# Two DMA issuers for the second tile's rows, and two number reads moved ahead of a loop

## The edit

For the second tile (tile 1), SyncE issues the four transfers of half 0 and the three small ones, and GpSimd the four of half 1, which count up a semaphore of their own, `in_half`. GpSimd issues them right after it has signalled that all scatters landed, and ahead of its paddings. VectorE waits for `in_half` for that half, and from the third tile on for a count of `in_xs[1]` that is smaller by one tile. SyncE waits for both before its paddings. Apart from this, VectorE and ScalarE read the two numbers whose sum is the last tile's index (`last`) ahead of the loop over the last expert's further tiles, where they stood behind it.

```diff
@@ SyncE
-            def load_rows(row, t):
+            def load_rows(row, t, halves=range(KC)):
                 if not isinstance(t, int) or t > 0:
                     sp.wait_ge(xs_free, t + 1)
                 src = xs[bass.ds(row, LR), 0:D].rearrange("(b p) (k a j) -> k a p b j", p=Q, k=KC, j=Q)
-                for k in range(KC):
+                for k in halves:
                     for a in range(QUADS):
                         sp.dma_start(xs_t[a * Q:(a + 1) * Q, k, :, :], src[k, a]).then_inc(in_xs[k], 16)
...
             sp.wait_ge(rows_there, 1)
             sp.wait_ge(tab_done, 1)
-            load_rows(TR, 1)
-
-            for k in range(KC):
-                sp.wait_ge(in_xs[k], 2 * QUADS * 16)
+            load_rows(TR, 1, range(1))
+
+            sp.wait_ge(in_xs[0], 2 * QUADS * 16)
+            sp.wait_ge(in_half, QUADS * 16)
             sp.wait_ge(in_meta, 2 * CH * 16)
@@ GpSimd
             pool.sem_inc(rows_there, 1)
+            pool.wait_ge(xs_free, 2)
+            src = xs[TR:TR + LR, 0:D].rearrange("(b p) (k a j) -> k a p b j", p=Q, k=KC, j=Q)
+            for a in range(QUADS):
+                pool.dma_start(xs_t[a * Q:(a + 1) * Q, 1, :, :], src[1, a]).then_inc(in_half, 16)
@@ ScalarE (the same on VectorE)
-            expert_rest(7)
             last = act.value_load(before_i[0:1, NE - 1:NE], min_val=0, max_val=MAX_TILES) + \
                 act.value_load(n_i[0:1, NE - 1:NE], min_val=MIN_TILES, max_val=EXPERT_TILES)
+            expert_rest(7)
@@ VectorE
             def turn(t, k):
-                dve.wait_ge(in_xs[k], QUADS * 16 * t + QUADS * 16)
+                if k == 0 or isinstance(t, int) and t == 0:
+                    dve.wait_ge(in_xs[k], QUADS * 16 * t + QUADS * 16)
+                elif isinstance(t, int) and t == 1:
+                    dve.wait_ge(in_half, QUADS * 16)
+                else:
+                    dve.wait_ge(in_xs[k], QUADS * 16 * t)
```

More of the change, by code:

```diff
@@ L211, in moe_block @@
         in_xs = [sem(f"in_xs{k}") for k in range(KC)]
+        in_half = sem("in_half")
         in_meta = sem("in_meta")
@@ L1546, in _ @@
             expert_first(NE - 1, 1, split=False)
-            expert_rest(NE - 1)
             last = dve.value_load(before_i[0:1, NE - 1:NE], min_val=0, max_val=MAX_TILES) + \
                 dve.value_load(n_i[0:1, NE - 1:NE], min_val=MIN_TILES, max_val=EXPERT_TILES)
+            expert_rest(NE - 1)
             y_back(last + 1)
```

## The computation

```python
x = x + tanh(g_xattn) * mha(layernorm(x), ctx, ctx, mask)      # 16 heads, 77 keys
x_flat = layernorm(x).reshape(-1, 256)
top_v, top_i = top_k(x_flat @ gate_w.T, 2)
combine = einsum('tk,tke->et', softmax(top_v), one_hot(top_i, 8))
for e in range(8):                                               # FI = 1024
    hidden = silu(x_flat @ wg[e].T) * (x_flat @ wu[e].T)
    acc += combine[e][:, None] * (hidden @ wd[e].T)
x = x + tanh(g_ffn) * acc
```

## Baseline

| | |
|---|---|
| time, median of 3 runs | 521.29 us (520.26 to 521.98) |
| profiled execution, its own time | 522.45 us |
| its span | 520.8 us |
| TensorE (PE) busy | 468.9 us, 90% |
| VectorE (DVE) busy | 335.6 us, 64% |
| ScalarE (ACT) busy | 264.8 us, 51% |
| GpSimd (POOL) busy | 205.2 us, 39% |
| mean granted TensorE clock | 0.974 |

### Its profile

How to read it: one execution, slowest core, us unless ns; L and a number is a source line. 1 busy time by engine, 2 the same in 40 slices (tenths; PEclk the granted TensorE clock), 3 DMA queues, 4 the chain that set the end, 5 groups by cost and what they waited for, 6 DMA issues and landing times.

```text
span 520.8 us, 11137 instructions
## 1 busy us (share of the span) xinstructions
PE 468.9 (90%) x3340; PEld 431.5 (83%) x3341; DVE 335.6 (64%) x856; ACT 264.8 (51%) x586; POOL 205.2 (39%) x207
## 2 busy tenths in 40 slices
PE   0998989999999488999999999999999999999970
PEld 0565777787888388989999999999999999999960
DVE  4785776785877477458468468469468469454450
ACT  2544576565665464455356456456456356443430
POOL 6396545558777563123033033033133132132033
PEclk9999999999999689999999999999999999999995
DMA  8940000008111525956435435435535531331221
GB/s 276 340 138 1 1 0 2 2 11 321 75 42 53 138 103 138 331 69 178 111 45 172 115 45 169 112 44 169 116 44 169 118 41 12 37 36 20 32 24 16
DMA packets 64129, 50.34 MB, mean 97 GB/s; under 512 B 50304, under 2 KB 58368, under 8 KB 60768
## 3 DMA queue, kind: packets, MB, share of 16 engines
q1 hardware_dynamic: 53872, 22.91, 17.7%
q0 software_dynamic: 7488, 10.35, 10.5%
q10 hardware_dynamic: 2736, 16.68, 9.3%
HBM read 33.82 MB, written 16.62 MB: 97 GB/s over the span
## 4 chain that ended last, share of the span: by engine, by line
PE 47%; DVE 3%; DMA 3%; issue 3%; SPq 3%; POOL 1%; ACT 1%; DVEq 0%; POOLq 0%; ACTq 0%
PE ps L1078 31%; PE ps L1088 14%; PE ps L1101 2%; SPq L361 2%; DVE w_lo L1505 1%; DMA xs_t<-xs 1%; POOL xs L504 1%; DMA xs<-pad_rows 1%; POOL out L589 1%; DMA xs<-big,slot 1%; DVE ht L1484 1%; DMA meta_t<-xs 1%; DVE y L1498 1%; ACT sg L766 0%; ACT xt L757 0%
## 5 line engine op out<-in xcount | busy, mean ns | idle before, releaser
L1078 PE MATMUL ps<-xt,w_hi 128*128 128x282 f32 x1024 | 196.7, 296 | 6.0 <-ACT xt L757 2.2
L589 POOL DMA_INDIRECT out<-y,idx x48 | 74.4, 1551 | 228.5 <-DVE y L1498 220.7
L1078 PEld LDWEIGHTS ps<-xt,w_hi 128*128 128x128 f32 x1024 | 155.2, 191 | 8.6 <-ACT xt L757 3.2
L1088 PE MATMUL ps<-ht,w_hi 128*128 128x282 f32 x512 | 118.9, 293 | 0.8 <-DVE ht L1484 0.8
L1078 PE MATMUL ps<-xt,w_lo 128*128 128x282 f32 x512 | 108.7, 294 | 0.0
L1479 DVE TENSOR_TENSOR hid<-sg,ps 128x282 f32<-128x282 f32 x128 | 57.3, 447 | 65.5 <-ACT sg L766 64.0
L766 ACT ACTIVATE sg<-ps 128x282 f32<-128x282 f32 x128 | 52.0, 407 | 87.3 <-PE ps L1078 85.5
L1088 PEld LDWEIGHTS ps<-ht,w_hi 128*128 128x128 f32 x512 | 88.3, 189 | 1.5 <-DVE ht L1484 1.5
L1484 DVE TENSOR_TENSOR ht<-hid,ht 128x282 fp32r<-128x282 f32 x128 | 57.7, 451 | 38.5 <-ACT ht L770 36.4
L1078 PEld LDWEIGHTS ps<-xt,w_lo 128*128 128x128 f32 x512 | 82.4, 190 | 0.0
L770 ACT CAST ht<-hid 128x282 fp32r<-128x282 f32 x128 | 54.9, 429 | 45.2 <-DVE hid L1479 45.1
(11 more groups left out here) (163 smaller groups left out, 580.7 us busy)
## 6 DMA issues: line engine op xcount, KB each, us to landing
w_raw<-in_wg_t ACTq DMA_DIRECT2D x5, 1024.0 KB, 4.8
w_raw<-in_wu_t ACTq DMA_DIRECT2D x5, 1024.0 KB, 4.8
w_raw<-in_wd_t ACTq DMA_DIRECT2D x5, 1024.0 KB
xs_t<-xs SPq DMA_DIRECT2D x136, 36.0 KB, 2.2
xs<-pad_rows SPq DMA_DIRECT2D x12, 297.0 KB, 8.7
w_raw<-in_wg_t SPq DMA_DIRECT2D x3, 1024.0 KB, 7.4
w_raw<-in_wu_t SPq DMA_DIRECT2D x3, 1024.0 KB, 10.9
w_raw<-in_wd_t SPq DMA_DIRECT2D x3, 1024.0 KB
```

The lines of the kernel that those rows point to most:

```text
L589: pool.indirect_dma_start(out_rows, bass.IndirectOffsetOnAxis(ap=idx[0:TC, c:c + 1], axis=0), y[0:TC, c, :], None, bounds_check=NTOK - 1, ...
L1078: mm = pe.matmul(ps[2 * (i % 2) + m][:, 0:TR], lhsT=w[:, m, k * FI + i * P:k * FI + (i + 1) * P], rhs=xt[:, part, k, :], start=(k == 0 and ...
L1088: mm = pe.matmul(ps[4 + c][:, 0:TR], lhsT=w[:, 2, j * D + c * P:j * D + (c + 1) * P], rhs=ht[:, part, j, :], start=(j == 0 and part == 0 a ...
```

## On the chip

The edit hardly moved the run time (+0.33%).

| | before | after |
|---|---|---|
| time, median of 14 runs each | 522.34 us (520.26 to 523.04) | 523.70 us (522.35 to 526.81) |
| ratio to before, 95% interval | | 1.0033 (1.0018 to 1.0048) |
| span of the profiled execution | 520.8 us | 522.2 us |
| TensorE busy | 468.9 us | 470.4 us |
| mean granted TensorE clock | 0.974 | 0.973 |

The account below looks back on a forecast made before the run. The prediction took TensorE to set the pace, waiting for rows around the second tile. It summed 1.1 us at the third tile's landing and 0.37 us at the end to about 1.5 us: 521.3 to 519.8 us, range 518.4 to 521.4.

Parts of the forecast that it names:

- The first half of the sum: Second tile's load: four issues fewer on SyncE, about 1.8 us; small transfers land near 204.2 us, GpSimd's last 204.6, 1.4 ahead.
- The late end: GpSimd's fourth issue starts by 202.5 us at latest, from issues 0.63 us busy or 1.62 us apart; landing by 205.5 us.
- The step that failed: Third tile's rows: of the 1.4 us lead, about 1.1 us remains at their landing, behind queued weights and later GpSimd paddings.
- The strongest way to the other side: GpSimd's slow issues and late paddings meeting weights land the third tile's rows 2 us later, near 523 us; slower given 0.08.
- The end: Last result's copy: with the reads earlier, VectorE starts together with ScalarE at 503.99 us instead of 504.36 us, 0.37 us less.

## Review

### Why the prediction was wrong

The kernel was forecast to become 1.5 us faster (519.8 us, range 518.4 to 521.4 us). It became slower: 523.70 us, a ratio to before of 1.0033 (1.0018 to 1.0048). The forecast started from 521.3 us, the median of three runs; over 14 runs the kernel before took 522.34 us, so 1.0 us of the distance between forecast and result is the starting point.

**Main cause.** The shorter load of the second tile only let TensorE arrive sooner at a second wait whose end did not move. The third tile's rows landed at 226.53 us, and at 226.58 us before. In the second tile TensorE no longer waited 0.73 us for the second half, and it reached a fixed point of the tile, the transposing of the result of the tile before, at 213.69 us instead of 214.69 us. At the start of the third tile it then waited 1.88 and 0.16 us instead of 0.56 and 0.55 us, and behind this longer wait its granted clock fell to the 1.2 GHz level: 0.59 of full speed on average over 228 to 232 us, where it was 1.00 before. The same 18 matmuls took 3.98 us instead of 2.72 us. The 1.00 us won is lost again in the wait (0.93 us more), and the 1.26 us of slow clock come on top; they are the loss (+1.21 us at the same fixed point of the third tile, +1.22 us at that of the last tile's result). With that wait filled by 14 matmuls whose result is not used, and nothing else changed, the clock stayed at 1.00 and the kernel took 522.81 us, 1.2 us less than the split load alone on the same chip (524.02 us; that one lacks the moved reads, which come out at nothing). That is 0.9 us above the kernel before on that chip (521.92 us), a ratio of 1.0010 (0.9992 to 1.0028): no difference can be told, and whether a smaller second cause is in it stays open. The Trainium skill, "TensorE: Matmul & The Clock Gate", section "What's actually happening", says that the default state is the throttled one and that activity releases it. The trace agrees, with 0.59 behind a 1.88 us wait and 1.00 where the wait was filled.

**The first half of the sum: SyncE's small transfers near 204.2 us, the last half near 204.6 us, 1.4 us ahead.** The mechanism was right and its size too small. From the last scatter's landing to the end of SyncE's load it took 5.1 us instead of 7.6 us: 2.5 us, of which 2.0 us are issue time (198.75 to 201.58 us instead of 198.49 to 203.35 us, where 1.8 us were forecast) and 0.5 us a faster landing of the last transfer (2.23 instead of 2.69 us), which the sum did not have. GpSimd's four issues took 2.53 us, beside SyncE's, and its half was transposed from 203.65 us, so it had landed by then, at the early end of the 203.6 to 205.5 us forecast. (The late end, 202.5 us for the start of its fourth issue, does not follow from the two figures given for it: three steps of 0.63 us end near 200.6 us, three of 1.62 us near 203.6 us.)

**The step that failed: "Of these 1.4 us I expect about 1.1 us at the third tile's landing".** It was 0.05 us, or 0.3 us counted from the last scatter's landing. The prediction named both things that stood in the way, the weights in the queues and GpSimd's paddings that come 2 to 3 us later, and took 0.3 us off for them. In fact the DMA engines are full from 209 to 224 us (a DMA share of 0.96 to 1.21 in every 3 us, before and after), and nearly the same bytes went through them: 257 GB/s from 200 to 224 us before and 260 GB/s after, about 6.2 MB. SyncE's lead was 2.2 us at the end of its load, 1.6 us at the start of its second padding, 0.5 us at that padding's landing, which took 5.31 us instead of 4.24 us, and 0.05 us at the landing of the third tile's rows. Paddings moved back by 2.2 us and weights moved up by 1.6 us met, and the median of GpSimd's six paddings took 7.7 us to land instead of 3.4 us. Two runs show that these bytes set the landing. With the weights put behind the rows the eight row transfers issued in 4.36 us instead of 10.60 us and the wait vanished (519.93 us, ratio 0.9957, 0.9941 to 0.9974). With GpSimd's paddings put behind the rows and behind the first addition to the output instead, the rows were there by 222.4 us, the weights still ahead. The Trainium skill, "DMA: Bandwidth & Descriptors", section "Issuing engines are not separate DMA queues", says the same of a second issuer: it saves only the sequencer's time to issue, since all transfers share the 16 DMA engines. The trace agrees in the main, with 2.0 of the 2.5 us saved in issue time and none at the landing behind the full queues.

**What was not in the sum at all: what a longer wait does to the clock.** The prediction took the path to the third tile as a shift of one landing. It did not ask what TensorE would do between its earlier arrival and an unmoved landing; that term, put at nothing, measured 1.26 us.

**The strongest way to the other side** (slow issues on GpSimd and late paddings that meet the weights, so that the rows land 2 us later and the time is near 523 us) had the sign and nearly the time, and half the mechanism: late paddings did meet the weights. But GpSimd's issues were not slow, and in the trace of the kernel after the rows did not land later; the loss there came from the clock. With the split load alone the traced execution, one of 525.75 us, did have them 1.2 us later than before, counted from the start of SyncE's load, so a part of this way occurs in some executions.

**The end: VectorE starts its last copy with ScalarE, 0.37 us less.** It did: both copies start at 505.57 us, and the time from the transposing in the last tile to that of its own result was 13.50 us instead of 13.89 us. The reads were taken as free in their new place, though. There they stand ahead of the loop's own two reads; VectorE's first product of the last tile came only at 487.35 us, TensorE waited for it, and the same distance one tile earlier was 19.88 us instead of 19.45 us. With the reads moved alone the kernel took 521.99 us, a ratio of 0.9995 (0.9980 to 1.0009): 0.42 us lost, 0.35 us won.

### What to carry to other kernels

Before a wait is shortened, look at the next wait on the same engine and at what ends it: if a full DMA queue does, the time won may only be idled away there, as here, and on TensorE the longer idle stretch can cost more by the clock (here 1.26 us). Moving issues to another engine gave issue time here (2.0 us) and nothing behind the full queue; there the order of the transfers was worth more: with the weights also put behind the rows that are needed first, the kernel was 2.2 us faster than before, and about 4 us faster than with the split load and the moved reads in the old order. A register read moved off a tail has to be priced in its new place as well.

### What the runs showed of the hardware that was not expected

A wait of 1.88 us, with 0.16 us soon after, stood ahead of a fall of TensorE's granted clock to 0.59 on average over 228 to 232 us, while two waits of 0.56 and 0.55 us at the same place left it at 1.00. A wait of 2.18 us ahead of the fourth tile, in the kernel with GpSimd's paddings put behind the third tile's rows, left it at 1.00 too in the traced execution, so the length of a wait alone does not tell. What does was not tried. That execution took 522.19 us at a mean granted clock of 0.975; four of its ten executions took 523.74 to 525.50 us, at 0.969 to 0.972, and the other six at most 523.04 us, at 0.973 to 0.976. The clock may have fallen behind a wait in those four, but no trace of them is there to show it. Across kernels the mean clock of a whole execution does not tell where it fell: before the change it is 0.78 from 175 to 200 us and 0.50 from 507 us on, where TensorE has no matmul left.
